# Padding small matmuls of both layers to the full array, with new orders of all engines

## The chip, the cores and the metric

One core of one Trainium2 chip runs the whole program. The metric is the device time of one execution in microseconds (us). Engines are called PE (TensorE), ACT (ScalarE), DVE (VectorE), POOL (GpSimd) and SP (SyncE); PEld is PE's loading of weights, which overlaps its matmuls.

## The reference

The input x is [32, 128, 128]: 32 sequences of 128 tokens of width 128. With it comes a context [32, 128, 96]. Two layers follow each other. Each has three parts, and after each part the running x becomes layernorm(x + part(x)). All is float32.

```
layer 0: attention      16 heads of 64, softmax(q k' / 8) v, projection + bias + x, layernorm
         cosine         v = x Wv' + bv, t = ctx Wt' + bt (both 64 wide),
                        dots(v, t) / (|v| |t|)              -> [128, 128] per sequence
         mixture        8 experts, best 2 of a softmax, capacity 256, gelu, width 512
layer 1: attention      16 heads of 64, unit-length q and k, 2 null keys and values per head,
                        a bias by distance, causal mask
         cross-attention 16 heads of 8 against the context
         mixture        8 experts, best 2, gelu, width 512
```

## The kernel before, in words

Five engines run five instruction streams that meet at semaphores. The work is cut by sequence: one sequence is one "s" of 32, a 128 x 128 tile. Stage A does layer 0's attention and cosine part and the choice of experts for all 32 sequences; stage F0 does layer 0's experts; stage D does layer 1's two attentions; stage F1 does layer 1's experts.

Stages A and D are software pipelines. Each engine has one list, `a_half(h)` or `d_half(h)`, of the pieces that it does in one half step h; `piece(h(-2))` works on sequence h - 2. The lists, one for each engine, are written out by hand, and each engine works through its list strictly in order. Some engines loop over pairs of halves, others have them unrolled (`run`, `run_straight`). A list says nothing of time: an engine that reaches a piece early waits there for its semaphores.

PSUM has eight banks. `A_ORDER` and `D_ORDER` (lines 430 and 442) say in which order PE fills banks, as (bank, name, ahead). `fill` on PE waits until the bank's earlier use has been drained; `read` on DVE or ACT waits until the bank is filled; `drained` gives it back. So the bank of a piece decides on whose copy PE waits before it may start: in D, S10 and S11 (the scores of the second eight heads) lie in banks 3 and 7, and bank 7 was last used by XP10, probabilities that ACT copies out in `p_copy(h(-2), 3)`.

PE's pieces have three shapes. Most use all 128 rows and 128 columns of the array. The scores (`a_scores` line 1930, `scores` 2110) use 64 rows, the outputs (`a_outputs` 1947, `outputs` 2138) 64 columns; in D, `x_scores` (2163) uses 32 rows and `x_outputs` (2173) 32 columns. And some small pieces are smaller than the array because their data is: in A `ctx_side` (1914) and `x1_side` (1967) make 64 columns, `dots` (1972) and `ctx_norm2` (1918) contract over 64 rows; in D `null_turn` (2132) turns a tile of 32 columns, and the last matmul of `project` (2147) contracts over the 32 null rows. A trace row shows the shape as rows*columns, for example 64*128. A float32 matmul appears as two passes (x2 for one product); a transpose by `turn` as one.

In A, PE takes the second scores of sequence h right after the outputs of sequence h - 1, and x's next tile (`a_x_turn`) two sequences ahead. SP loads x and the context two sequences ahead (`load_x`, line 497), and in the half of h = 0 it also issues layer 0's expert weights and the zeroing of two tables (lines 493 to 521) ahead of the x of sequence 3.

At the start ACT issues the loads of all small weights before its first instruction; it waits for a POOL memset (`null_zero`, line 867) before layer 1's. PE starts when eight of these loads (`c_weights`) have landed and ACT has copied two turned weights.

## Time and profile before

| what | us |
|---|---|
| median of 3 runs | 1868.07 (1866.42 to 1868.77) |
| the profiled execution: its own time | 1866.92 |
| its span, first to last instruction | 1865.1 |
| mean granted clock of PE, as a share | 0.944 |
| PE busy | 1591.2 (85%) |
| DVE busy | 1460.7 (78%) |
| ACT busy | 1253.4 (67%) |
| POOL busy | 1130.5 (61%) |

The profiled execution lies 1.15 us under the median. Stage A takes the span from about 30 to 625 us, F0 to 680, D to 1610, F1 the rest. "Busy" counts instructions that ran or stood in the engine; an instruction that waits inside the engine counts as busy. An idle time in brackets in a timeline row, as [1.42 <-ACT pT L889], is how long the engine stood before that row, and whose semaphore came last.

### The profile page before, as it was taken

To read this page: it belongs to the slowest core of one execution; us is meant where nothing else is said; L and a number is where in the kernel's file an instruction comes from. 1 tells how busy PE (TensorE), PEld (TensorE's weight loads), DVE (VectorE), ACT (ScalarE), POOL (GpSimd) and SP (SyncE) were. 2 spreads that over 40 slices of the span, in tenths; PEclk is the share of its full clock that TensorE was granted. 3 is DMA by queue.
4 is the path that set the end of the run, shared out by engine and by line. 5 is a ranking of instruction groups with operands and counts; after the bars stand their busy time and mean duration, and the time that the engine had idled before them with its cause. 6 is when DMAs were issued, how large, how long until landed. Compare 5 with 4: busy or idle time off the path is not lost.

```text
span 1865.1 us, 48448 instructions
## 1 busy us (share of the span) xinstructions
PE 1591.2 (85%) x13589; PEld 1224.2 (66%) x13590; DVE 1460.7 (78%) x4709; ACT 1253.4 (67%) x4793; POOL 1130.5 (61%) x2242
## 2 busy tenths in 40 slices
PE   3799999999997467999999999999999987598970
PEld 2688888888886355666666666666666666366650
DVE  1588898889888327898989898989898986566657
ACT  2577777777774237998988898889888886222210
POOL 3356666666666236567767766777777663366652
PEclk9899999999998679999999999999999998699995
DMA  5400000000000114000000000000000000111124
GB/s 173 103 9 15 14 14 16 16 12 15 16 14 10 57 29 147 11 17 12 16 15 12 14 15 14 12 15 17 11 15 15 14 4 7 36 50 48 49 57 120
DMA packets 76622, 58.62 MB, mean 31 GB/s; under 512 B 20928, under 2 KB 68192, under 8 KB 76256
## 3 DMA queue, kind: packets, MB, share of 16 engines
q1 hardware_dynamic: 55280, 33.11, 6.5%
q0 software_dynamic: 8448, 17.35, 4.0%
q10 hardware_dynamic: 12784, 6.94, 1.3%
q8 instruction: 39, 0.64, 0.1%
q14 instruction: 71, 0.58, 0.1%
HBM read 35.83 MB, written 19.44 MB: 30 GB/s over the span
## 4 chain that ended last, share of the span: by engine, by line
PE 35%; ACT 15%; DVE 6%; issue 4%; DMA 0%; POOL 0%; DVEq 0%; ACTq 0%; SPq 0%; POOLq 0%
PE bank L1874 9%; ACT probs L1010 8%; PE bank L2095 5%; PE bank L2169 4%; PE bank L2283 3%; PE bank L2295 3%; PE bank L2143 3%; ACT oT L1034 3%; PE bank L2116 2%; PE bank L2179 2%; DVE probs L1540 1%; ACT pT L889 1%; ACT a_wv L1033 1%; ACT a_wp L1033 1%; ACT a_wq L1033 1%
## 5 line engine op out<-in xcount | busy, mean ns | idle before, releaser
L1010 ACT ACTIVATE probs<-probs,neg_top 128x130 f32<-128x130 f32 (+1 forms) x1024 | 398.3, 405 | 2.3 <-DVE neg_top L1532 2.1
L1874 PE MATMUL bank<-ident,probs 128*128 128x128 f32 x1624 | 239.4, 279 | 42.6 <-issue 20.5
L1874 PEld LDWEIGHTS bank<-ident,probs 128*128 128x128 f32 x1624 | 189.0, 146 | 73.8 <-issue 51.5
L1010 ACT ACTIVATION_READ_ACCUMULATOR probs<-probs,neg_top 128x1 f32 x1024 | 207.6, 203 | 0.0
L902 ACT ACTIVATE probs<-bank,neg_top 128x128 f32<-128x128 f32 x512 | 181.7, 388 | 1.3 <-DVE neg_top L1169 1.3
L1152 DVE COPY pT<-bank 128x512 f32<-128x512 f32 (+2 forms) x272 | 152.4, 560 | 34.1 <-PE bank L1874 33.8
L660 POOL TENSOR_TENSOR probs<-probs,inv_sum 128x512 f32<-128x512 f32 x128 | 131.7, 1039 | 63.2 <-DVE inv_sum L1178 63.0
L889 ACT ACTIVATE pT<-bank 128x512 f32<-128x512 f32 x192 | 114.0, 594 | 51.5 <-PE bank L1874 49.5
L1152 DVE COPY oT<-bank 128x512 f32<-128x512 f32 x136 | 93.1, 684 | 70.4 <-PE bank L1952 40.6
L1128 ACT ACTIVATE o<-o 128x512 f32<-128x512 f32 x72 | 45.4, 630 | 147.4 <-DVE o L1783 147.4
L2095 PE MATMUL bank<-d_wkv,xT 128*128 128x512 f32 x256 | 137.6, 619 | 1.2 <-ACT qkT L889 0.9
L760 POOL TENSOR_TENSOR probs<-probs,inv_sum 128x512 f32<-128x512 f32 x128 | 131.4, 1047 | 4.6 <-DVE inv_sum L1559 2.8
L902 ACT ACTIVATION_READ_ACCUMULATOR probs<-bank,neg_top 128x1 f32 x512 | 117.3, 229 | 0.0
L2116 PE MATMUL bank<-qkT 64*128 64x128 f32 x1024 | 78.7, 296 | 43.6 <-ACT pT L889 41.9
L1905 PE MATMUL bank<-xT,a_wq 128*128 128x128 f32 x512 | 112.7, 302 | 1.0 <-ACT qkT L889 0.5
L1169 DVE TENSOR_REDUCE neg_top<-bank 128x4 f32<-128x512 f32 x128 | 86.3, 677 | 28.1 <-PE bank L1935 27.4
L2116 PEld LDWEIGHTS bank<-qkT 64*128 64x128 f32 x1024 | 65.9, 196 | 57.8 <-ACT pT L889 39.6
L1524 DVE TENSOR_TENSOR probs<-bank,alibi 128x512 f32<-128x512 f32 x128 | 85.8, 673 | 22.0 <-PE bank L2116 22.0
L1905 PE MATMUL bank<-xT,a_wk 128*128 128x128 f32 x512 | 100.5, 279 | 0.0
L889 ACT ACTIVATE qkT<-bank 128x512 f32<-128x512 f32 x130 | 76.1, 603 | 25.3 <-PE bank L1905 25.0
L1474 DVE TENSOR_REDUCE norm<-oT 128x8 f32<-128x512 f32 x128 | 86.8, 679 | 5.2 <-ACT oT L1034 3.8
L1905 PEld LDWEIGHTS bank<-xT,a_wq 128*128 128x128 f32 x512 | 79.1, 195 | 12.1 <-issue 7.0
(352 smaller groups left out, 4921.7 us busy)
## 6 DMA issues: line engine op xcount, KB each, us to landing
f_w<-in_L_ffn_W SPq DMA_DIRECT2D x32, 256.0 KB, 6.1
probs<-lists SPq DMA_DIRECT2D x72, 64.5 KB, 1.8
f_w<-results_of ACTq DMA_DIRECT2D x16, 256.0 KB, 3.9
ctx_in<-in_ctx SPq DMA_DIRECT2D x64, 48.0 KB, 1.8
xin<-in_x SPq DMA_DIRECT2D x32, 64.0 KB, 1.8
rows_in<-t_b SPq DMA_DIRECT2D x1, 2048.0 KB, 13.4
xin<-X SPq DMA_DIRECT2D x32, 64.0 KB, 1.9
t_b<-in_L_ffn_b SPq DMA_DIRECT2D x1, 2048.0 KB, 11.1
```

The source lines that it names most:

```text
L660: nc.gpsimd.tensor_tensor(heads, heads, inv_sum[:, g, par * 4:par * 4 + 4].unsqueeze(2).broadcast_to([128, 4, T]), ALU.mult).then_inc(norm ...
L760: nc.gpsimd.tensor_tensor(heads, heads, inv_sum[:, g, par * 4:par * 4 + 4].unsqueeze(2).broadcast_to([128, 4, T]), ALU.mult).then_inc(norm ...
L889: drained(use, name, nc.scalar.activation(out, src(b), func, **kw))
L902: done = nc.scalar.activation(probs[:, g, k, 0:T], b[:, j * T:(j + 1) * T], ACT.Exp, bias=neg_top[:, g, k:k + 1], accum_out=row_sum[:, g, ...
L1010: done = nc.scalar.activation(probs[:, unit % 2, k, first:], sims[:, unit % 2, k, first:], ACT.Exp, bias=neg_top[:, unit, k:k + 1], accum_ ...
L1152: drained(use, name, nc.vector.tensor_copy(out, src(b)))
L1169: nc.vector.tensor_reduce(neg_top[:, g, par * 4:par * 4 + 4], b[:, :].rearrange("p (j k) -> p j k", j=4), AX.X, ALU.max, negate=True).then ...
L1474: nc.vector.tensor_reduce(norm2[:, n * UNIT:(n + 1) * UNIT], squares[n % 2].rearrange("p (h d) -> p h d", d=HD), AX.X, ALU.add).then_inc(d ...
L1874: return nc.tensor.transpose(out, src, ident[0:k, 0:k])
L1905: done = nc.tensor.matmul(b[:, (2 * c + k) * T:(2 * c + k + 1) * T], w[:, (2 * n + c) * 128:(2 * n + c + 1) * 128], xT[:, s.parity * T:(s. ...
L2095: filled(DQ, f"{w}{half}", nc.tensor.matmul(b[:, :], srcT[:, s.parity * T:(s.parity + 1) * T], weights[:, at + half * BANK:at + (half + 1) ...
L2116: done = nc.tensor.matmul(banks[par][:, j * T:(j + 1) * T], qk_halves[rows, s.parity, 0, 4 * g + j, :], qk_halves[rows, s.parity, 1, 4 * g ...
```

## The change

The tensors tT, tT2, vT, vT2 grow from 64 to 128 partitions, the weights c_wvT and c_wtT from 64 to 128 columns (they now lie in the first part of o, and POOL sets that part to zero), the biases c_bv and c_bt to 128 partitions with zeros. null_p grows to 128 columns per sequence (in o too), null_pT and null_vw to 128 partitions. So `ctx_side`, `x1_side`, `dots`, `ctx_norm2`, `null_turn` and the last matmul of `project` use 128 rows and 128 columns. ACT and DVE handle the same number of elements per partition as before. All lists of A and D and both bank orders are new. ACT's loads of c_bv and c_bt move behind its other six loads and wait for POOL's memset; `a_x_turned` waits for v1 of two sequences before, `x_turned` for v0 also. Lines that are left out, the lists of DVE and POOL and ACT's in A among them, hold only new orders of the same pieces. In A, PE takes outputs(h - 2) in the half in which it takes scores(h), and turns x one sequence ahead where it was two.

```diff
@@ -226,8 +226,8 @@
-        c_wv, c_wvT, c_bv = sb("c_wv", XH, D), sb("c_wvT", 128, XH), sb("c_bv", XH, 1)
-        c_wt, c_wtT, c_bt = sb("c_wt", XH, CD), sb("c_wtT", CD, XH), sb("c_bt", XH, 1)
+        c_wv, c_bv = sb("c_wv", XH, D), sb("c_bv", 128, 1)
+        c_wt, c_bt = sb("c_wt", XH, CD), sb("c_bt", 128, 1)
@@ -241,13 +241,14 @@
+        c_wvT, c_wtT = o[:, 0, 0:128], o[0:CD, 0, 128:256]
-        tT, tT2 = sb("tT", XH, UNROLL * T), sb("tT2", XH, UNROLL * T)
-        vT, vT2 = sb("vT", XH, UNROLL, T), sb("vT2", XH, UNROLL, T)
+        tT, tT2 = sb("tT", 128, UNROLL * T), sb("tT2", 128, UNROLL * T)
+        vT, vT2 = sb("vT", 128, UNROLL, T), sb("vT2", 128, UNROLL, T)
@@ -261,7 +262,7 @@
-        null_v, null_vw = sb("null_v", 2 * HEADS, 128), sb("null_vw", 2 * HEADS, D)
+        null_v, null_vw = sb("null_v", 2 * HEADS, 128), sb("null_vw", 128, D)
@@ -308,7 +309,7 @@
-        null_p, null_pT = sb("null_p", 128, UNROLL, 2 * HEADS), sb("null_pT", 2 * HEADS, T)
+        null_p, null_pT = o[:, 0, 0:UNROLL * 128].rearrange("p (u n) -> p u n", u=UNROLL), sb("null_pT", 128, T)
@@ -426,11 +427,11 @@
-        A_ORDER = [(2, "cT", 0), (0, "P01", -1), (7, "P00", -1), (6, "P11", -1), (4, "S00", 0), (1, "S01", 0),
-                   (7, "qk2", 0), (0, "O0", -1), (6, "x1T", -2), (3, "O1", -1), (7, "S10", 0), (6, "S11", 0),
-                   (0, "vT", -2), (2, "C", -5), (5, "v1", 0), (4, "D", -2), (0, "qk0", 1), (3, "x2T", -3),
-                   (2, "Y", -1), (5, "xT", 2), (1, "L", -3), (3, "qk3", 1), (2, "tT", 0), (0, "qk1", 1), (4, "v0", 0),
-                   (1, "tnr", -1), (6, "P10", 0), (3, "tn", 0)]
+        A_ORDER = [(0, "vT", -3), (7, "O0", -2), (2, "O1", -2), (1, "D", -3), (0, "qk2", 0), (2, "v0", -1),
+                   (4, "x2T", -4), (6, "tT", -1), (0, "Y", -2), (7, "L", -4), (3, "qk0", 0), (0, "tn", -1),
+                   (4, "cT", 0), (6, "tnr", -2), (5, "P10", -1), (1, "qk1", 0), (3, "P00", -1), (0, "qk3", 0),
+                   (7, "P01", -1), (1, "S00", 0), (6, "S01", 0), (5, "C", -5), (2, "xT", 1), (0, "v1", -1),
+                   (7, "x1T", -2), (4, "S10", 0), (3, "S11", 0), (1, "P11", -1)]
@@ -439,14 +440,13 @@
-        D_ORDER = [(6, "L", -3), (3, "P11", -1), (0, "kT0", 0), (5, "qT1", 0), (2, "O0", -1), (7, "O1", -1),
-                   (5, "k1", 1), (0, "XP00", -2), (3, "PN", -1), (4, "XP01", -2), (2, "S00", 0), (1, "S01", 0),
-                   (0, "N", 0), (5, "nT", 1), (6, "k0", 1), (7, "kT1", 0), (3, "q1", 1), (6, "q0", 1), (1, "Y", -1),
-                   (7, "XP10", -2), (4, "XP11", -2), (3, "S10", 0), (7, "S11", 0), (6, "XR", -2), (2, "x4T", -1),
-                   (5, "XO", -2), (4, "qx", -1), (2, "v1", 0), (7, "kx", 0), (1, "v0", 0), (4, "X00", -1),
-                   (3, "X01", -1), (7, "Z", -2), (5, "vx", 0), (0, "P01", 0), (7, "P00", 0), (2, "xT", 2),
-                   (4, "cT", 1), (6, "qT0", 1), (5, "X10", -1), (7, "X11", -1), (2, "x5T", -2), (4, "C", -3),
-                   (1, "P10", 0)]
+        D_ORDER = [(7, "X10", -2), (0, "X11", -2), (3, "O0", -1), (5, "O1", -1), (2, "qT1", 0), (1, "qT0", 0),
+                   (7, "PN", -1), (0, "XP01", -2), (5, "kT1", 0), (1, "S00", 0), (7, "S01", 0), (5, "XP00", -2),
+                   (0, "k0", 1), (4, "Y", -1), (7, "v1", 0), (6, "nT", 1), (2, "XP11", -2), (1, "XP10", -2),
+                   (4, "S10", 0), (5, "S11", 0), (0, "q1", 1), (3, "XR", -2), (2, "x4T", -1), (1, "q0", 1),
+                   (5, "xT", 2), (7, "vx", 0), (4, "qx", -1), (3, "XO", -2), (1, "v0", 0), (3, "Z", -2), (2, "kx", 0),
+                   (4, "P00", 0), (0, "P01", 0), (6, "X00", -1), (3, "X01", -1), (5, "kT0", 1), (7, "k1", 2),
+                   (0, "cT", 1), (4, "C", -3), (6, "x5T", -2), (2, "P10", 0), (1, "N", 1), (5, "P11", 0), (6, "L", -2)]
@@ -587,6 +587,9 @@
+            nc.gpsimd.memset(c_bv[:], 0.0)
+            nc.gpsimd.memset(c_bt[:], 0.0)
+            nc.gpsimd.memset(o[:, 0, 0:256], 0.0).then_inc(consts_set, 1)
@@ -595,7 +598,7 @@
-            pool.wait_ge(consts_set, 2)
+            pool.wait_ge(consts_set, 3)
@@ -614,6 +617,7 @@
+            nc.gpsimd.memset(null_vw[:], 0.0)
...
@@ -855,12 +859,13 @@
-            act.dma_start(c_bv[:], L0_xattn_bv.rearrange("(n a) -> n a", a=1)).then_inc(c_weights, 16)
-            act.dma_start(c_bt[:], L0_xattn_bt.rearrange("(n a) -> n a", a=1)).then_inc(c_weights, 16)
+            act.wait_ge(consts_set, 1)
+            act.dma_start(c_bv[0:XH, :], L0_xattn_bv.rearrange("(n a) -> n a", a=1)).then_inc(c_weights, 16)
+            act.dma_start(c_bt[0:XH, :], L0_xattn_bt.rearrange("(n a) -> n a", a=1)).then_inc(c_weights, 16)
@@ -889,8 +894,8 @@
-            copy(SETUP, "wvT", 0, c_wvT[:], lambda b: b[:, 0:XH])
-            copy(SETUP, "wtT", 0, c_wtT[:], lambda b: b[0:CD, 0:XH])
+            copy(SETUP, "wvT", 0, c_wvT[:, 0:XH], lambda b: b[:, 0:XH])
+            copy(SETUP, "wtT", 0, c_wtT[:, 0:XH], lambda b: b[0:CD, 0:XH])
@@ -904,6 +909,8 @@
+                if s.start >= UNROLL:
+                    read(act, AQ, "v1", Seq(s.start - UNROLL, s.reg))
@@ -926,8 +933,8 @@
-                nc.scalar.activation(tT[:, at], b[0:XH, 0:T], ACT.Identity, bias=c_bt[:, 0:1])
-                drained(AQ, "tT", nc.scalar.activation(tT2[:, at], b[0:XH, 0:T], ACT.Square, bias=c_bt[:, 0:1]))
+                nc.scalar.activation(tT[:, at], b[:, 0:T], ACT.Identity, bias=c_bt[:, 0:1])
+                drained(AQ, "tT", nc.scalar.activation(tT2[:, at], b[:, 0:T], ACT.Square, bias=c_bt[:, 0:1]))
@@ -938,8 +945,8 @@
-                nc.scalar.activation(vT[:, s.parity, :], b[0:XH, 0:T], ACT.Identity, bias=c_bv[:, 0:1])
-                drained(AQ, "vT", nc.scalar.activation(vT2[:, s.parity, :], b[0:XH, 0:T], ACT.Square, bias=c_bv[:, 0:1]))
+                nc.scalar.activation(vT[:, s.parity, :], b[:, 0:T], ACT.Identity, bias=c_bv[:, 0:1])
+                drained(AQ, "vT", nc.scalar.activation(vT2[:, s.parity, :], b[:, 0:T], ACT.Square, bias=c_bv[:, 0:1]))
@@ -957,26 +964,26 @@
+                a_x_turned(h(-1))
...
-                a_x_turned(h(0))
@@ -995,7 +1002,7 @@
-            copy(NULLS, "null_vw", 0, null_vw[:], lambda b: b[0:2 * HEADS, 0:D])
+            copy(NULLS, "null_vw", 0, null_vw[0:2 * HEADS, :], lambda b: b[0:2 * HEADS, 0:D])
@@ -1015,6 +1022,7 @@
+                    read(act, DQ, "v0", Seq(s.start - UNROLL, s.reg))
@@ -1087,36 +1095,36 @@
+                o_copy(h(-2))
+                q_turned(h(-1), 0)
+                d_exps(h(-3), 3, first_four)
+                q_turned(h(-1), 1)
+                d_exps(h(-3), 3, last_four)
+                raw(h(0), 0)
+                p_copy(h(-3), 2)
+                d_exps(h(-1), 0, first_four)
+                normed_turned(h(0))
+                d_exps(h(-1), 0, last_four)
+                p_copy(h(-3), 3)
+                guessed_norms(h(0), "k")
+                raw(h(0), 3)
+                x_inverse_turned(h(-3))
+                x4_turned(h(-2))
+                raw(h(0), 2)
+                x_queries(h(-2))
+                d_exps(h(-1), 1, first_four)
+                x_turned(h(1))
+                d_exps(h(-1), 1, last_four)
+                p_copy(h(-1), 0)
+                x_keys(h(-1))
-                q_turned(h(0), 0)
+                guessed_norms(h(0), "q")
+                raw(h(1), 1)
-                q_turned(h(0), 1)
-                o_copy(h(-1))
-                p_copy(h(-2), 2)
-                raw(h(1), 1)
-                d_exps(h(-2), 3, first_four)
-                normed_turned(h(1))
-                raw(h(1), 0)
-                d_exps(h(-2), 3, last_four)
-                raw(h(1), 3)
-                raw(h(1), 2)
-                d_exps(h(0), 0, first_four)
-                guessed_norms(h(1), "k")
-                p_copy(h(-2), 3)
-                d_exps(h(0), 0, last_four)
-                x_inverse_turned(h(-2))
-                x4_turned(h(-1))
-                guessed_norms(h(1), "q")
-                x_queries(h(-1))
-                x_keys(h(0))
-                d_exps(h(0), 1, first_four)
-                d_exps(h(0), 1, last_four)
-                x_turned(h(2))
-                p_copy(h(0), 0)
...
@@ -1551,7 +1559,7 @@
-                copy(DQ, "PN", s, null_pT[:], lambda b: b[0:2 * HEADS, 0:T])
+                copy(DQ, "PN", s, null_pT[:], lambda b: b[:, 0:T])
...
@@ -1722,8 +1730,9 @@
+            nc.vector.memset(null_p, 0.0).then_inc(null_zero, 1)
-            dve.wait_ge(null_zero, 2)
+            dve.wait_ge(null_zero, 3)
@@ -1913,12 +1922,12 @@
-                filled(AQ, "tT", nc.tensor.matmul(b[0:XH, 0:T], c_wtT[:], cT[:, 0:T], start=True, stop=True))
+                filled(AQ, "tT", nc.tensor.matmul(b[:, 0:T], c_wtT[:], cT[:, 0:T], start=True, stop=True))
-                filled(AQ, "tn", nc.tensor.matmul(b[:, 0:1], tT2[:, s.parity * T:(s.parity + 1) * T], ones[0:XH, 0:1],
+                filled(AQ, "tn", nc.tensor.matmul(b[:, 0:1], tT2[:, s.parity * T:(s.parity + 1) * T], ones[:, 0:1],
@@ -1966,13 +1975,13 @@
-                filled(AQ, "vT", nc.tensor.matmul(b[0:XH, 0:T], c_wvT[:], x1T[:, s.parity, :], start=True, stop=True))
+                filled(AQ, "vT", nc.tensor.matmul(b[:, 0:T], c_wvT[:], x1T[:, s.parity, :], start=True, stop=True))
-                filled(AQ, "D", nc.tensor.matmul(b[:, T:T + 1], vT2[:, s.parity, :], ones[0:XH, 0:1], start=True, stop=True))
+                filled(AQ, "D", nc.tensor.matmul(b[:, T:T + 1], vT2[:, s.parity, :], ones[:, 0:1], start=True, stop=True))
@@ -1999,32 +2008,32 @@
+                x1_side(h(-3))
+                a_outputs(h(-2), 0)
+                a_outputs(h(-2), 1)
+                dots(h(-3))
+                a_qk(h(0), 2)
+                a_v(h(-1), 0)
+                x2_turn(h(-4))
+                ctx_side(h(-1))
+                a_project(h(-2))
+                a_route(h(-4))
+                a_qk(h(0), 0)
+                ctx_norm2(h(-1))
+                ctx_norm_row(h(-2))
+                a_p_turn(h(-1), 1, 0)
+                a_qk(h(0), 1)
+                a_p_turn(h(-1), 0, 0)
+                a_qk(h(0), 3)
-                a_p_turn(h(-1), 0, 0)
+                a_scores(h(0), 0)
+                places(h(-5), AQ, a_chosen, SOFTMAX + CHOOSING)
+                a_x_turn(h(1))
+                a_v(h(-1), 1)
+                x1_turn(h(-2))
+                a_scores(h(0), 1)
-                a_scores(h(0), 0)
-                a_qk(h(0), 2)
-                a_outputs(h(-1), 0)
-                x1_turn(h(-2))
-                a_outputs(h(-1), 1)
-                a_scores(h(0), 1)
-                x1_side(h(-2))
-                places(h(-5), AQ, a_chosen, SOFTMAX + CHOOSING)
-                a_v(h(0), 1)
-                dots(h(-2))
-                a_qk(h(1), 0)
-                x2_turn(h(-3))
-                a_project(h(-1))
-                a_x_turn(h(2))
-                a_route(h(-3))
-                a_qk(h(1), 3)
-                ctx_side(h(0))
-                a_qk(h(1), 1)
-                a_v(h(0), 0)
-                ctx_norm_row(h(-1))
-                a_p_turn(h(0), 1, 0)
-                ctx_norm2(h(0))
@@ -2133,7 +2142,7 @@
-                filled(DQ, "PN", turn(b[0:2 * HEADS, 0:T], null_p[:, s.parity, :], 128))
+                filled(DQ, "PN", turn(b[:, 0:T], null_p[:, s.parity, :], 128))
@@ -2205,46 +2214,46 @@
-                d_route(h(-3))
-                p_turn(h(-1), 1, 1)
-                qk_turn(h(0), "k", 0)
-                qk_turn(h(0), "q", 1)
+                x_scores(h(-2), 1)
-                qkv(h(1), "k", 1)
-                p_turn(h(-2), 2, 0)
+                qk_turn(h(0), "q", 1)
+                qk_turn(h(0), "q", 0)
+                qk_turn(h(0), "k", 1)
-                nulls(h(0))
+                p_turn(h(-2), 2, 0)
+                qkv(h(1), "k", 0)
+                project(h(-1))
+                qkv(h(0), "v", 1)
-                qkv(h(1), "k", 0)
-                qk_turn(h(0), "k", 1)
+                p_turn(h(-2), 3, 1)
+                p_turn(h(-2), 3, 0)
+                scores(h(0), 1)
-                qkv(h(1), "q", 0)
-                project(h(-1))
-                p_turn(h(-2), 3, 0)
-                p_turn(h(-2), 3, 1)
-                scores(h(0), 1)
+                qkv(h(1), "q", 0)
+                x_turn(h(2))
+                x_values(h(0))
+                x_queries(h(-1))
-                x_queries(h(-1))
-                qkv(h(0), "v", 1)
+                qkv(h(0), "v", 0)
+                x_project(h(-2))
-                qkv(h(0), "v", 0)
+                p_turn(h(0), 0, 0)
+                p_turn(h(0), 0, 1)
-                x_project(h(-2))
-                x_values(h(0))
-                p_turn(h(0), 0, 1)
-                p_turn(h(0), 0, 0)
-                x_turn(h(2))
+                qk_turn(h(1), "k", 0)
+                qkv(h(2), "k", 1)
-                qk_turn(h(1), "q", 0)
-                x_scores(h(-1), 1)
+                places(h(-3), DQ, chosen, CHOOSING)
-                places(h(-3), DQ, chosen, CHOOSING)
+                nulls(h(1))
+                p_turn(h(0), 1, 1)
+                d_route(h(-2))
```

## Rows read from the trace of the kernel before

**Rows 1.** Busy time by stretch: length, PE, PEld, DVE, ACT, POOL, PE clock, DMA
```profile
91.79:572.00 480.21, 480.21 (x4363) 398.62 (x4362) 422.28 (x1573) 353.14 (x1434) 308.47 (x524) 1.00 0.05 14
...
745.00:1536.00 791.00, 725.88 (x6640) 536.38 (x6638) 702.82 (x2057) 705.55 (x2757) 557.09 (x1056) 0.98 0.07 14
...
1099.27:1126.16 26.89, 24.68 (x232) 18.24 (x233) 24.65 (x73) 24.32 (x96) 19.53 (x37) 1.00 0.08 14
1126.16:1154.56 28.40, 26.19 (x232) 19.41 (x233) 23.82 (x73) 24.37 (x96) 19.52 (x37) 0.94 0.09 13
```
**Rows 2.** Timeline of PE in one half of layer 0's loop (start, duration, what)
```profile
299.66 1.16 PE L1935 MATMUL bank<-qkT 64*128 64x128 f32 x16
300.75 0.43 PE L1969 MATMUL bank<-x1T,c_wvT 128*64 128x128 f32 x2
301.12 0.39 PE L1996 MATMUL bank<-hot,upto 128*128 x2
...
303.15 0.49 PE L1905 MATMUL bank<-xT,a_wq 128*128 128x128 f32 x2
303.48 0.39 PE L1905 MATMUL bank<-xT,a_wk 128*128 128x128 f32 x2
303.70 0.39 PE L1905 MATMUL bank<-xT,a_wq 128*128 128x128 f32 x2
...
316.69 1.16 PE L1935 MATMUL bank<-qkT 64*128 64x128 f32 x16
```
**Rows 3.** Timeline of PE in two halves of layer 1's loop
```profile
1102.64 0.27 PE L1874 MATMUL bank<-ident,null_p 128*32 128x128 f32 x1
1102.75 0.60 PE L1874 MATMUL bank<-ident,probs 128*128 128x128 f32 x4
...
1110.21 0.48 PE L2152 MATMUL bank<-null_vw,null_pT 32*128 32x128 f32 x2
1110.63 1.09 PE L1874 MATMUL bank<-ident,probs 128*128 128x128 f32 x8
1113.14 1.16 PE L2116 MATMUL bank<-qkT 64*128 64x128 f32 x16 [1.42 <-ACT pT L889]
...
1114.60 1.08 PE L2179 MATMUL bank<-pT,x_vw 128*32 128x128 f32 x32
1115.61 0.49 PE L2161 MATMUL bank<-x1T,x_wq 128*128 128x128 f32 x2
...
1117.02 1.02 PE L2095 MATMUL bank<-d_wkv,xT 128*128 128x512 f32 x2
1117.97 1.16 PE L2169 MATMUL bank<-x_kT,o 32*128 32x128 f32 x16
...
1140.00 1.90 PE L2116 MATMUL bank<-qkT 64*128 64x128 f32 x16 [1.42 <-ACT pT L889]
```
**Rows 4.** Timeline of the weight loads of PE in the half of rows 2
```profile
300.75 0.19 PEld L1969 LDWEIGHTS bank<-x1T,c_wvT 128*64 128x64 f32 x2
...
303.15 0.30 PEld L1905 LDWEIGHTS bank<-xT,a_wq 128*128 128x128 f32 x2
```
**Rows 5.** Timeline of the first 70 us: the queue of SP, then PE
```profile
61.98 1.70 SPq L500 DMA_DIRECT2D xin<-in_x  x1
...
67.65 0.48 PE L1874 MATMUL bank<-ident,xin 128*128 128x128 f32 x1 [9.56 <-DMA xin<-in_x]
```
**Rows 6.** Timeline of the start: POOL, then the queue of ACT
```profile
8.48 0.19 POOL L618 MEMSET null_v<- 32x128 f32 x1
...
8.71 0.34 ACTq L868 DMA_DIRECT2D d_wq<-in_L_attn_Wq  x1
```
**Rows 7.** Timeline of ACT in the stretch of rows 3
```profile
1116.13 1.50 ACT L1073 ACTIVATE o<-bank,in_group_bq,in_group 128x128 f32<-128x128 f32 x4 [0.75 <-PE bank L2161]
```
**Rows 8.** Groups of DVE's instructions by shape, 130 to 520 us (busy, mean ns)
```profile
L1222 DVE TENSOR_SCALAR cosine<-t_norm_row,v_norm 128x128 f32<-128x128 f32 x23 | 26.2, 1140 | 0.0
...
L1193 DVE TENSOR_SCALAR t_norm_l<-ones,t_norm 128x128 f32<-128x128 f32 x23 | 6.3, 272 | 0.0
```

More of the change, by code:

```diff
@@ new lines, in a_half @@
+                a_choose(h(-4), 11)
+                cosine_norms(h(-2))
+                a_project(h(-1))
+                a_choose(h(-4), 12)
+                a_route_logits(h(-3))
+                a_inverse(h(0), 1, 1)
+                cosines(h(-2))
+                a_choose(h(-3), 0)
+                a_list_rows(h(-5), 3)
+                ctx_norm2(h(0))
+                a_choose(h(-3), 1)
+                y_norm(h(-1))
+                a_p_copy(h(0), 0)
+                a_maxima(h(1), 0, 0)
@@ L1355, in a_half @@
+                a_choose(h(-3), 2)
+                a_list_rows(h(-5), 4)
+                x1_norm(h(-1))
+                a_maxima(h(1), 0, 1)
+                a_v_copy(h(0))
+                a_list_rows(h(-4), 0)
+                a_choose(h(-3), 3)
+                a_maxima(h(1), 1, 0)
+                a_choose(h(-3), 4)
+                a_p_copy(h(0), 1)
+                a_choose(h(-3), 5)
+                x2_norm(h(-2))
                 ctx_norm_columns(h(0))
                 a_choose(h(-3), 6)
+                a_list_rows(h(-4), 1)
@@ L1676, in d_half @@
                 biased(h(0), 1, 1)
-                x_outputs(h(-2))
+                choose(h(-3), 6)
                 maxima(h(0), 1)
                 mixed(h(3))
+                x_outputs(h(-2))
+                choose(h(-3), 7)
+                summed(h(1), 3)
+                summed(h(1), 2)
                 x_project(h(-2))
-                v_copy(h(0))
+                x_values(h(0))
                 aggregate(h(-2), BACK)
+                squared_norms(h(1), "q")
+                p_copy(h(0), 0)
@@ L1703, in d_half @@
+                k_turned(h(1), 1)
+                list_rows(h(-3), 4)
+                p_copy(h(-1), 2)
                 x3_norm(h(3))
                 choose(h(-2), 0)
-                null_p_copy(h(0))
-                list_rows(h(-3), 3)
+                biased(h(1), 0, 1)
+                biased(h(1), 0, 0)
                 choose(h(-2), 1)
-                p_copy(h(-1), 2)
-                null_products(h(1))
-                list_rows(h(-3), 4)
-                summed(h(2), 1)
+                maxima(h(1), 0)
@@ L1712, in d_half @@
                 choose(h(-2), 2)
+                front_norm(h(2))
+                summed(h(2), 0)
+                front_variance(h(3))
+                project(h(0))
+                choose(h(-2), 3)
+                aggregate(h(0), MIDDLE)
+                x_inverse(h(-1))
             nc.vector.tensor_reduce(in_group[:], ident[:].rearrange("p (r a j) -> p a r j", a=4, j=XHD), AX.XY, ALU.add)\
```

146 lines of the change are left out of this document (55 added, 91 removed).

## The prediction

> **What bounds the kernel now.** I read the busy time by stage first, because the two large stages have different limits. In stage A, PE is busy for 480.21 of 480.21 us at a clock of 1.00, while DVE is busy for 88% and ACT for 74% [rows 1]. One half of A lasts 17.03 us, from one second scores to the next [rows 2], so the stretch holds 28 halves. Nothing but PE's own work sets A's pace. In stage D, PE, DVE and ACT are busy for 92%, 89% and 89% [rows 1]: three engines in lockstep, none of them full. A half of D takes 26.89 us, and some take 28.40 [rows 1].
>
> Next the timeline of PE, for what fills A. A pair of passes of a full 128 x 128 product steps on by 0.22 us (303.48 to 303.70). The first such pair behind a 64-row piece takes 0.33 (303.15 to 303.48), and `x1_side`, with 64 columns between 64-row scores and a full piece, takes 0.37 (300.75 to 301.12) [rows 2]. So PE pays when its shape changes: 0.11 us in the one place, 0.15 for two changes, or 0.07 each, in the other. I take 0.10, nearer the first, because leaving a 64-row piece for a full one is the commoner case here.
>
> Last the waits. In D the largest wait of PE stands before the second scores: 1.42 us in both halves shown, for ACT's copy of probabilities [rows 3]. In the second of these halves the scores then take 1.90 us where 1.16 is usual [rows 3], and that half has a granted clock of 0.94 [rows 1]: behind the wait the clock is for some us at 1.2 GHz where it was at 2.4. D's mean clock of 0.98, between 0.94 and 1.00 [rows 1], makes such halves about a third of all; on the timeline I count 6 among 21. Each lasts 28.40 less 26.89, or 1.5 us longer, so D loses about 0.43 per half, 13 us in 30 halves (791 us at 27.3 are 29, and the ramps count for one).
>
> **The change part by part.**
>
> Stage A, shapes. By the old list of PE, a half changes shape 14 times (scores, outputs twice with a full turn between, `x1_side`, `dots`, `ctx_side`, `ctx_norm2`). By the new one, with the four small pieces full and the outputs side by side, 6 times. Eight fewer at 0.10 are 0.8 us, and with PE never idle all of it lies on the path: 28 x 0.8 = 22 us. Bounds: 0.07 gives 16 us, 0.11 gives 25; below, nothing, if another engine takes over. The next limit is DVE, with 422.28 us busy in the stretch [rows 1], 15.0 per half, against PE's new 16.2. ACT has 12.5. The elements per partition of the copies and activations do not grow.
>
> The padding doubles the columns of two weight loads in A. The 64-column loads of a pair last 0.19 us, the 128-column ones 0.30 [rows 4], yet pairs with 0.30 of loading step on by 0.22 [rows 2], so loads run under matmuls; I add nothing. The Trainium skill speaks against the change here: "TensorE: Matmul & The Clock Gate", section LDWEIGHTS, puts a load at the number of columns over 1.2 GHz, whatever the rows. As an estimate from that page, 64 more columns on four loads are 0.21 us per half, 6 us in 28 halves if nothing hid them, and the sum would be that much higher; the trace of before hides them.
>
> Stage A, x's tile. The x of sequence 3 is issued at 61.98, behind the expert weights and tables, and PE stands 9.56 us for it at 67.65 [rows 5]. With the new list PE meets this tile one half later, so the rest of one half and most of the next stands in front of the wait. But half 0 has less to do while the first softmax runs, which takes part of it back. SP's own list is unchanged, and its x waits only for POOL's `a_biases`, which in both lists stands behind the normalising of sequence 0. Gain between 0 and 9.6; I take 6.
>
> Stage A, waits. `a_x_turned` stands on ACT behind `x1_turned`; PE makes x1's turn behind the v1 that is now waited for, so the wait is over when ACT arrives. Behind it on ACT are the exponentials of the first eight heads, on which PE's turns wait; at most they would be late by v1's own length, about 1 us like v0's [rows 3]; price 0.
>
> Start. POOL has four more memsets ahead of `null_zero`, on which ACT's loads of layer 1 hang (8.48, then 8.71) [rows 6]. Two are a column wide, one is as wide as the 0.2 us memset shown and one twice as wide [rows 6]: I take 0.5, between 0.2 and 0.8. DVE's memset of null_p before D, of the wider kind, lies beside ACT's and PE's own null work. The wait for the first memset in front of c_bv costs ACT nothing: six issues stand ahead of it, the loads of layer 1 and every ACT instruction behind it, and those wait until 8.7 anyway.
>
> Stage D, shapes. The null matmul of `project` takes 0.42 us (1110.21 to 1110.63) where a full pair takes 0.22 [rows 2, 3]; padded, it joins the product before it. `null_turn` steps on by 0.11 (1102.64 to 1102.75) [rows 3], half a full pair for its single pass, so it pays nothing now and gains nothing. The second `x_scores` stands right before the outputs, which saves one change more. Three changes at 0.10 are 0.3 us per half, 0 to 0.45.
>
> Stage D, order. The 1.42 us wait comes from bank 7: the scores follow XP10 there, which ACT copies behind four exponentials and two norms. In the new bank order S10 follows Y in bank 4, and S11 follows XP00 in bank 5, which ACT now copies ahead of the exponentials of unit 0. So this wait goes. What is late next? With 24.65 us of DVE and 24.32 of ACT in a half of 26.89 [rows 1], the lockstep can give at most 2.2 us. Y is now drained by DVE at the end of its list, `normed_turn` waits for DVE's `front_norm` behind its maxima, and the turn of P10 waits for POOL. I let a third of the wait come through, 0.47; bounds 0 and 1.9. With shorter waits I let half of the slow-clock halves go: 6.5 us of 13.
>
> Stage D, the wait for v0. `x_turned` on ACT now waits for v0, with four exponentials behind it, on whose result PE's turns wait. On PE, x_outputs and v0 stand after the queries: 1.01 and 0.95 us [rows 3]. On ACT the four scalings of the queries alone take 1.5 [rows 7], and four exponentials follow before `x_turned`. So 0; the upper bound, with v0 exposed, is 0.95 per half, 28 us.
>
> Sum, against the profiled 1866.92: 22 + 6 - 0.5 + 30 x (0.3 + 0.47) + 6.5 = 57, so 1810 us. The median of the runs lies 1.15 above the profile, so 1811; I say 1810.
>
> **The rivals.**
>
> 1. D keeps its pace: the wait for ACT goes and another of the same length takes its place, because three engines are within 0.4 us of each other [rows 1]. For it: DVE and ACT lose no work. Against it: only one large wait of PE was there. Time: 1867 - 28 = 1839.
> 2. DVE becomes A's limit. The same shape takes 1140 ns at line 1222 and 272 at line 1193 [rows 8], and in the slow place a POOL instruction runs beside it, so DVE's 15.0 us hold waits that move with the order. If DVE keeps its 2.0 us of idle time, A stays at 17.0 and only x and D remain: 1867 - 35 = 1832. The Trainium skill, "SBUF — State Buffer", section Who interferes with whom, says that DVE and POOL share a pair of ports that one of them holds for a whole instruction; these two rows agree.
> 3. D falls to its floor of about 24.7: 30 x 2.2 + 13 + 28 = 107, so 1760.
> 4. Slower: the slow clock. If the new order of D holds one wait of more than 1.42 us in every half, as at v0 or `normed_turn`, and the clock falls behind each, 21 more halves pay 1.5 us, 32 in all, and the wait itself adds, say, the 0.95 of v0, 28. Less A's 28 that is 1867 + 32 = 1899. It decides from a half of D about 0.9 us longer than the old mean of 27.3, 28.2.
> 5. The change does not do what it says: the 0.10 us are not the price of a shape but of the order of operands, A stays, and D's lockstep takes the rest: 1863 to 1867.
>
> **How the numbers follow.** The forecast has 0.50, rival 1 0.19, rival 2 0.10, rival 3 0.08, rival 4 0.08, rival 5 0.05. About 0.2% (3.7 us) is what a measurement of this kernel tells from no change. Faster by more: 0.50 + 0.19 + 0.10 + 0.08 = 0.87; slower 0.08; same 0.05. The range goes from 1770, where A has its upper bound and D most of rival 3, to 1856, where A gains 0.4 us per half, 11 in all, and nothing else comes; rivals 4 and 5 and half of 3 lie outside, 0.17 in all.
>
> **What would show it.** Right: halves of A of 16.2 us with PE still at 100%; `x1_side` and `ctx_side` stepping on by 0.22; no 9.56 us wait for x; the last matmul of `project` at 0.22; halves of D below 26.3 and fewer with a clock under 1.00. Wrong: idle time of PE in A that ends with DVE, which is rival 2; a wait of PE in D of over 1.4 us in each half, and a clock of 0.94 throughout, which is rival 4; or unchanged steps at padded pieces, which is rival 5.

## The result and the profile after

The changed kernel takes 1811.93 us (1811.16 to 1816.18) where the kernel before takes 1868.42: a ratio of 0.9698, 95% interval 0.968 to 0.9715. The prediction was 1810. Its profiled execution has a span of 1809.7 us, 55.4 less than before. The total is near; the parts are not where I put them. From the two timelines of PE, by points that both kernels pass:

| stretch | before, us | after, us | gained |
|---|---|---|---|
| start to first scores of sequence 3 | 91.79 | 81.26 | 10.5 |
| from there to F0's first product (28 halves of A and its tail) | 544.19 | 508.85 | 35.3 |
| F0's first product to the first `x_queries` of D | 98.12 | 96.02 | 2.1 |
| first to last `x_queries` (31 halves of D) | 837.93 | 831.52 | 6.4 |
| from there to F1's first product | 43.51 | 41.77 | 1.7 |
| F1 | 249.56 | 250.28 | -0.7 |

Busy time by stretch in the changed kernel, for [rows 1]: A, D, and two halves of D.

```profile
90.00:550.00 460.00, 455.31 (x4410) 398.16 (x4408) 405.01 (x1651) 345.87 (x1449) 326.17 (x542) 1.00 0.05 15
740.00:1500.00 760.00, 677.55 (x6419) 519.13 (x6419) 704.28 (x1996) 680.38 (x2650) 537.40 (x1014) 0.99 0.07 14
1090.43:1117.75 27.32, 24.27 (x231) 18.46 (x231) 25.41 (x73) 24.52 (x96) 19.67 (x38) 1.00 0.08 14
1117.75:1144.88 27.13, 23.76 (x229) 18.01 (x227) 25.01 (x73) 24.10 (x96) 19.18 (x38) 1.00 0.08 14
```

In A PE is still busy for 99%. A half now lasts 15.79 us (one first row of `dots` to the next: 308.36, 324.15), not 17.03: 1.24 less. In D most halves last 27.1 to 27.3: the undisturbed half of before took 26.89 [rows 1], so these are longer, while the halves at a clock of 0.94 are gone up to 1390 us. Over the loop the mean half is 27.27 (763.07 to 1390.23, 23 halves) where it was 27.31. D kept its pace. DVE's own work grew: the 73 instructions that kept it busy for 24.65 us in the undisturbed half of before [rows 1] now take 25.41 in the first half shown, and 25.4 on average over the loop.

PE in one half of A, for [rows 2] (start, duration):

```profile
308.36 0.49 PE L1983 MATMUL bank<-tT,vT 128*128 128x128 f32 x2
...
310.77 0.39 PE L1925 MATMUL bank<-cT,o 96*128 96x128 f32 x2
310.99 1.95 PE L1968 MATMUL bank<-a_wp,oT 128*128 128x128 f32 x16
312.78 0.29 PE L1993 MATMUL bank<-c_wg,x2T 128*128 128x8 f32 x2
...
313.90 0.28 PE L1930 MATMUL bank<-ones,tT 128*128 128x1 f32 x2
314.04 0.29 PE L1883 MATMUL bank<-ident,ctx_in 128*96 128x128 f32 x1
...
321.93 0.39 PE L1978 MATMUL bank<-x1T,o 128*128 128x128 f32 x2
322.25 1.97 PE L1961 MATMUL bank<-pT,v 128*64 128x128 f32 x32
324.15 0.49 PE L1983 MATMUL bank<-tT,vT 128*128 128x128 f32 x2
```

The padded `ctx_side` steps on by 0.22 us (310.77 to 310.99), the price of a full pair, with 128 columns of weights to load. Its loads begin 0.11 us ahead of its matmuls and run beside them:

```profile
310.66 0.30 PEld L1925 LDWEIGHTS bank<-cT,o 96*128 96x128 f32 x2 [0.29 <-issue]
```

The padded `x1_side` (L1978) steps on by 0.32, not by the 0.22 that the prediction named as a sign: the 64-column outputs now stand right behind it, so a change of shape is left there. The long wait for x [rows 5] has shrunk to 0.32:

```profile
67.33 0.33 PE L1883 MATMUL bank<-ident,xin 128*128 128x128 f32 x1 [0.32 <-DMA xin<-in_x]
```

What D waits for now is on another engine than the one I watched. First a line of DVE's waits between 800 and 1450 us (in total, times, longest), then one of DVE and some of POOL in the half that begins at 1090.43:

```profile
DVE x L1451 <- POOL d_rstd L714: 34.8, 23, 3.2
```

```profile
1115.54 0.35 DVE L1451 TENSOR_SCALAR x<-y,d_mean_var,d_rstd 128x128 f32<-128x128 f32 x1 [1.40 <-POOL d_rstd L714]
```

```profile
1107.15 0.18 POOL L788 TENSOR_TENSOR pool_waits<-ones 1x1 f32<-1x1 f32 x1 [2.23 <-DVE list_to L1647]
1107.51 1.10 POOL L790 DMA_INDIRECT lists<-staged_x,list_to  x1 [0.17 <-issue]
1108.91 0.98 POOL L790 DMA_INDIRECT lists<-staged_x,list_to  x1 [0.30 <-issue]
1109.92 0.74 POOL L779 TENSOR_TENSOR staged_x<-x,ones 128x256 f32<-128x256 f32 x1
...
1112.23 1.03 POOL L726 DMA_INDIRECT picked<-rows_out,picked_row  x1 [0.49 <-issue]
1113.57 0.97 POOL L726 DMA_INDIRECT picked<-rows_out,picked_row  x1 [0.30 <-issue]
1114.56 0.20 POOL L711 TENSOR_TENSOR d_var_eps<-d_mean_var,eps 128x1 f32<-128x1 f32 x1
1114.84 0.57 POOL L714 TENSOR_TENSOR d_rstd<-d_var_eps,minus_half 128x1 f32<-128x1 f32 x1
```

POOL stands 2.23 us for `list_to`, then issues the two transfers of `spread_rows` (L790), does `keep` (L779 and two more, 1.3 us) and `pick` (up to L726, with two transfers), and only then the `d_rstd` of x4's normalisation, for which DVE stands 1.40 us. DVE is busy for 25.41 of the 27.32 us, so this wait is most of what it has left.

### The profile page after: what moved, and what is told of

The parts are those of the page before. It is cut to its first block, busy times and chain, and to the rows that moved or that the text cites. A ratio compares the mean times of both kernels' runs of the same rounds, so it can differ in the third digit from the quotient of the medians.

```text
span 1809.7 us, 48585 instructions
## 1 busy us (share of the span) xinstructions
PE 1532.3 (85%) x13589; PEld 1217.4 (67%) x13590; DVE 1460.8 (81%) x4710; ACT 1244.1 (69%) x4793; POOL 1138.9 (63%) x2246
## 4 chain that ended last, share of the span: by engine, by line
PE 19%; DVE 18%; issue 13%; POOL 8%; DMA 1%; ACT 1%; DVEq 0%; POOLq 0%; SPq 0%; ACTq 0%
PE bank L1883 5%; PE bank L2304 4%; PE bank L2292 3%; PE bank L2178 3%; DVE probs L1548 2%; POOL picked L726 2%; DVE summed L1462 2%; DVE x L1451 2%; DVE probs L1532 2%; DVE neg_top L1540 2%; POOL lists L790 2%; POOL d_rstd L714 1%; DVE neg_top L1555 1%; POOL staged_x L779 1%; DVE norm L1482 1%
## 5 line engine op out<-in xcount | busy, mean ns | idle before, releaser
L1883 PE MATMUL bank<-ident,probs 128*128 128x128 f32 x1624 | 252.8, 280 | 47.0 <-issue 19.6
L664 POOL TENSOR_TENSOR probs<-probs,inv_sum 128x512 f32<-128x512 f32 x128 | 135.1, 1065 | 36.1 <-DVE inv_sum L1186 35.3
L1160 DVE COPY oT<-bank 128x512 f32<-128x512 f32 x136 | 99.4, 731 | 36.0 <-PE bank L1883 27.8
L907 ACT ACTIVATION_READ_ACCUMULATOR probs<-bank,neg_top 128x1 f32 x512 | 112.3, 219 | 0.0
L1914 PE MATMUL bank<-xT,a_wq 128*128 128x128 f32 x512 | 105.9, 289 | 4.2 <-ACT probs L907 2.5
L1548 DVE TENSOR_SCALAR probs<-bank 128x512 f32<-128x512 f32 x128 | 87.4, 684 | 13.5 <-PE bank L2178 9.4
L2125 PE MATMUL bank<-qkT 64*128 64x128 f32 x1024 | 74.6, 284 | 18.0 <-DVE null_pT L1160 17.8
L833 POOL DMA_INDIRECT results_of<-v,t_row x72 | 72.8, 1011 | 19.6 <-issue 10.9
```

The lines of the kernel that those rows point to most:

```text
L664: nc.gpsimd.tensor_tensor(heads, heads, inv_sum[:, g, par * 4:par * 4 + 4].unsqueeze(2).broadcast_to([128, 4, T]), ALU.mult).then_inc(norm ...
L907: done = nc.scalar.activation(probs[:, g, k, 0:T], b[:, j * T:(j + 1) * T], ACT.Exp, bias=neg_top[:, g, k:k + 1], accum_out=row_sum[:, g, ...
L1160: drained(use, name, nc.vector.tensor_copy(out, src(b)))
L1548: drained(DQ, f"X{g}{par}", nc.vector.tensor_scalar(sims[:, g, par * 4:par * 4 + 4, NNULL:], b[:, :].rearrange("p (j k) -> p j k", j=4), l ...
L1883: return nc.tensor.transpose(out, src, ident[0:k, 0:k])
L1914: done = nc.tensor.matmul(b[:, (2 * c + k) * T:(2 * c + k + 1) * T], w[:, (2 * n + c) * 128:(2 * n + c + 1) * 128], xT[:, s.parity * T:(s. ...
```

## The experiments

**Layer 0 narrow again (a_unpadded).** Orders and banks of the changed kernel, the four small products 64 wide.

```diff
-matmul(b[:, 0:T], c_wtT[:], cT[:, 0:T], ...)
+matmul(b[0:XH, 0:T], c_wtT[:, 0:XH], cT[:, 0:T], ...)
...
```

> The changed kernel with the four small products of layer 0 (x1_side, dots, ctx_side, ctx_norm2) 64 wide again; orders and banks stay new. Theory, shapes cost PE time: five changes more per half at 0.10 us (dots one, ctx_side two, ctx_norm2 two), 0.5 us, so halves of A of 16.3 us where the changed kernel has 15.79, and 28 of them are 14 us: about 1826. Rival, the step is the price of the order of operands and the padding does nothing: halves of 15.8 us and 1812. Either way PE stays busy throughout A.

1831.53 us, ratio 0.9807 (0.9791 to 0.9824). Halves of A take 16.48 us, 0.69 more, and 28 of them 19 us. PE in one such half, to be held against the rows of the changed kernel above:

```profile
320.64 0.43 PE L1925 MATMUL bank<-cT,o 96*64 96x128 f32 x2
321.00 2.05 PE L1968 MATMUL bank<-a_wp,oT 128*128 128x128 f32 x16
322.89 0.29 PE L1993 MATMUL bank<-c_wg,x2T 128*128 128x8 f32 x2
...
324.10 0.38 PE L1930 MATMUL bank<-ones,tT 64*128 64x1 f32 x2
324.41 0.31 PE L1883 MATMUL bank<-ident,ctx_in 128*96 128x128 f32 x1
```

The narrow piece steps on by 0.36 us (0.22 padded) and the projection behind it by 1.89 (1.79 padded): both the way in and the way out cost, and the way out is charged to the next row. `ctx_norm2` steps on by 0.31 (0.14 padded). Shapes cost time; five changes cost 0.69, or 0.14 each, not 0.10. PE is busy for all of 240 to 500 us in both kernels, so this is PE's own time.

**Padding alone (pad_only).** The changed kernel with the five order lists and the banks of before in both layers.

> The changed kernel's padding with the orders and banks of the kernel before, in both layers. Theory, shapes cost PE time: by steps of the trace of before, x1_side 0.15 us, v1 ahead of dots with dots and the row of ones 0.35, ctx_side with the pair behind it 0.25, ctx_norm2 0.17, together 0.9 us per half, halves of A of 16.1 us; at 0.10 per change it would be 0.7 and 16.3. 28 halves: 20 to 26 us. D's null product 0.2 us per half at most, 0 to 6 us. Time 1836 to 1848. Rival, the new order alone made A faster: halves of A stay at 17.0 and the time at 1862 to 1868.

1852.15 us, ratio 0.9919 (0.9903 to 0.9936): 15 us, less than the 20 to 26 expected. The third to fifth half of A take 16.04 to 16.11 us, 0.91 to 0.98 less than before; by the old list of PE the padding takes seven changes away, so 0.13 to 0.14 each. But from the seventh half on they take 16.51. PE's only line of waits in A:

```profile
PE bank L1926 <- DVE y L1208: 6.6, 24, 0.4
```

`ctx_side` stands 0.26 us in each half for a bank that DVE has not drained, and the pair before it runs 0.17 longer. With the old orders PE now waits for DVE: rival 2's mechanism, in part. DVE alone is not the limit, as it is busy for 15.4 us of the 16.51 and stands 0.4 in most halves for PE and for ACT; the engines hold each other up. In the kernel before DVE is busy for 15.1 us of a half of A, in the two kernels with the new orders for 14.1, with the same number of instructions. Together with a_unpadded, a half of A takes:

| | narrow | padded |
|---|---|---|
| orders of before | 17.02 | 16.51 |
| new orders | 16.48 | 15.79 |

The padding alone and the orders alone give 0.5 us in each half of A, both together 1.24. D's halves are 26.9 with some of 28.3, as before.

**Layer 1's null row narrow again (d_unpadded).** The changed kernel with the null row of layer 1 32 wide.

```diff
-matmul(b[:, 0:D], null_pT[:], null_vw[:], ...)
+matmul(b[:, 0:D], null_pT[0:2 * HEADS, :], null_vw[0:2 * HEADS, :], ...)
...
```

> The changed kernel with the null row of layer 1 32 wide again; orders and banks stay new. The prediction's term, 0.2 to 0.3 us per half on PE's path: 6 to 9 us more in 30 halves, 1818 to 1821. Theory formed from the trace of the changed kernel: D's half of 27.2 us is now set by DVE and POOL (DVE stands 1.4 us for POOL's d_rstd and is busy for nearly all the rest, while PE has about 2.5 us idle in a half), so 0.2 us more on PE changes nothing: 1812, within 2 us.

1810.07 us, ratio 0.9696 (0.9681 to 0.9711), that of the changed kernel. The 0.2 us on PE are real (the product steps on by 0.42 narrow and by 0.23 padded) and worth nothing while DVE and POOL set D's half.

**POOL's list in D.** Five kernels move `keep`, the middle `d_rstd` or both among four steps that follow each other in the changed list: `spread_rows`, `keep` | `pick`, the middle `d_rstd` (the bar is the end of the half).

The edit of keep_first; the other four move the same calls.

```diff
+                keep(h(-2))
                 spread_rows(h(-3))
-                keep(h(-2))
```

| kernel | order in POOL's list | us | half of D |
|---|---|---|---|
| changed kernel | spread, keep, pick, rstd | 1811.93 | 27.1 to 27.3 |
| keep_first | keep, spread, pick, rstd | 1764.80 | 25.1, 25.4, some of 26.3 |
| middle_first | spread, keep, rstd, pick | 1862.43 | 27.6, 27.9 and 30 |
| keep_middle | keep, spread, rstd, pick | 1866.91 | 27.9 and 30 to 33 |
| keep_last | spread, pick, rstd, keep | 1789.48 | 26.3, 26.5 |
| pick_only | spread, pick, keep, rstd | 1807.99 | 27.0, 27.2 |

> The changed kernel with two steps of POOL in layer 1 changed over: keep ahead of spread_rows instead of behind it. Theory, POOL is late with d_rstd of the middle normalisation because spread_rows waits 2.2 us for list_to and then keep (1.4 us) and pick stand ahead of it: keep then runs in the 2.2 us, d_rstd comes 1.4 us earlier, the 1.4 us for which DVE stands in each half go, and a half of D falls from 27.2 to about 26.0 us (not below 25.4, which is what DVE is busy): 30 halves, about 1776, 1765 to 1790. Rival, PE, DVE and ACT are in lockstep and another wait of the same length takes its place: halves of 27.2 and 1812.

> The changed kernel with POOL's middle d_rstd ahead of pick in layer 1, keep left where it is. Theory, what costs 1.4 us per half is the place of that d_rstd in POOL's list and nothing else about keep: two indirect transfers of 1 us each no longer stand ahead of it, DVE's wait goes and a half falls to 25.3 to 26.0: 1760 to 1785. Rival, keep_first gained because spread_rows and its transfers were moved: halves of 27.0 or more, 1800 or more.

> The changed kernel with both: keep ahead of spread_rows, and the middle d_rstd ahead of pick. Theory, with keep_first DVE is busy for 25.3 of 25.3 us in most halves, so d_rstd still earlier gives only what the 6 halves of 26.3 lose, 6 us at most: 1758 to 1766. Rival, the picks come too late for DVE behind it: slower than keep_first's 1765 by over 5 us.

> The changed kernel with keep moved behind both pick and the middle d_rstd: both come 1.4 us earlier, as in keep_first, but keep comes later instead of earlier. Theory, what sets D's half in the changed kernel is that POOL reaches pick and the middle d_rstd 1.4 us late behind list_to, spread_rows and keep: halves of 25.1 to 26.4 as in keep_first, 1760 to 1772. Rival, keep itself had to be early: halves of 26.5 or more, 1790 or more.

> The changed kernel with keep moved between pick and the middle d_rstd: pick comes 1.4 us earlier, that d_rstd comes when it came. Theory, in the changed kernel DVE stands for d_rstd and pick is just in time, so pick alone brings nothing: halves of 27.1 to 27.3, 1808 to 1816. Rival, the transfers of pick are what is late and d_rstd is not: halves near 25.4, under 1775.

keep_first is faster than both kernels: ratio to the kernel before 0.9445 (0.9425 to 0.9465), 47 us under the changed kernel. The wait for `d_rstd` goes from the ordinary halves, and none of its length takes its place. The time is just under the 1765 to 1790 expected; DVE's own work is shorter too: 24.68 us in the half shown below, where the changed kernel has 25.41. pick_only (0.968, 0.9654 to 0.9706) confirms that `pick` alone was not late. middle_first (0.9974, 0.9959 to 0.999) refuted its theory; keep_middle (0.9974, 0.9955 to 0.9993) went as its rival said, for the same reason. DVE's largest wait in middle_first, between 800 and 1400 us:

```profile
DVE summed L1462 <- DMA picked<-rows_out,picked_row: 48.7, 21, 2.8
```

DVE's aggregate for x4 stands at the end of its list, so in middle_first POOL waits 1.17 us for it ahead of `pick`, and its transfers come 2.3 us too late in each half. The `d_rstd` is short, but `pick` must not stand behind it. keep_last (0.9574, 0.955 to 0.9598) came out at the edge of its rival's range: in an ordinary half of either kernel DVE stands for nothing over 0.3 us, yet its halves are 1.1 us longer than keep_first's. Of keep_first, then of keep_last: the busy time of a half (length, PE, PEld, DVE, ACT, POOL), the group of the first `summed` on DVE (busy, mean ns), and this instruction in one half with POOL's next; for keep_last also x's normalisation after x4, with POOL's `keep`.

```profile
1042.63:1067.76 25.13, 23.86 (x230) 18.48 (x230) 24.68 (x73) 24.25 (x96) 19.44 (x38) 1.00 0.10 15
...
L1462 DVE SCALAR_TENSOR_TENSOR summed<-picked,picked_w,X 128x128 f32<-128x128 f32 x21 | 10.0, 476 | 0.0
...
1043.13 0.34 DVE L1462 SCALAR_TENSOR_TENSOR summed<-picked,picked_w,X 128x128 f32<-128x128 f32 x1
...
1043.26 2.17 POOL L764 TENSOR_TENSOR probs<-probs,inv_sum 128x512 f32<-128x512 f32 x2
```

```profile
1042.00:1068.30 26.30, 23.97 (x230) 18.45 (x231) 25.84 (x73) 24.26 (x96) 19.41 (x37) 1.00 0.09 15
...
L1462 DVE SCALAR_TENSOR_TENSOR summed<-picked,picked_w,X 128x128 f32<-128x128 f32 x20 | 24.2, 1209 | 0.0
...
1049.54 0.72 POOL L779 TENSOR_TENSOR staged_x<-x,ones 128x256 f32<-128x256 f32 x1
1049.69 0.65 DVE L1451 TENSOR_SCALAR x<-y,d_mean_var,d_rstd 128x128 f32<-128x128 f32 x1
...
1053.00 1.22 DVE L1462 SCALAR_TENSOR_TENSOR summed<-picked,picked_w,X 128x128 f32<-128x128 f32 x1
...
1053.03 2.08 POOL L764 TENSOR_TENSOR probs<-probs,inv_sum 128x512 f32<-128x512 f32 x2
```

DVE does the same 73 instructions and is busy 1.16 us longer. The first `summed` takes 0.34 us where it starts 0.13 us ahead of a POOL instruction, and 1.22 where it starts 0.03 us ahead of one. That is 0.88 of the 1.16. The other 0.3 is the normalisation: 0.65 beside `keep`, where keep_first and the changed kernel (1115.54) have 0.35. So the rival's point, that `keep` has to be early, holds in part. DVE sets D's half in both kernels, and in these rows the length of its work goes with what POOL does beside it.

**The copy of null_pT earlier (null_copy_early).** Edited from keep_first.

```diff
+                null_p_copy(h(0))
                 o_copy(h(0))
                 list_rows(h(-3), 2)
-                null_p_copy(h(0))
```

> keep_first with DVE's copy of null_pT moved ahead of its copy of oT, on which PE stands 0.7 us in each half of keep_first. Theory, in keep_first DVE is busy for all of a half and sets it, so this wait of PE costs nothing: 1762 to 1768, halves of 25.1 and 25.4 as before. Rival, PE's wait is on the path: 0.5 us per half, 15 us, 1750.

1781.22 us, 0.9534 (0.951 to 0.9558): slower than keep_first by 16 us, which neither side expected. PE's 0.7 us wait is gone; the first `summed` now takes 1203 ns on average as in keep_last, 0.73 us more per half, and halves take 26.1 to 26.3.

**Out of POOL's way (mixed_later).** Edited from keep_first.

```diff
                 maxima(h(0), 1)
-                mixed(h(3))
...
                 inverse(h(0), 1)
+                mixed(h(3))
```

> keep_first with DVE's mixed (the two summed instructions) moved from behind the second maxima to behind inverse, to a place where POOL runs only short instructions. Theory: in keep_first DVE sets D's half, and its own work is longer where a long POOL instruction runs beside it: the two summed take 1.35 us there and 2.23 in keep_last and null_copy_early, which is why these two are 0.9 to 1.1 us per half slower without waiting for anything. Beside short ones the pair takes 0.8 to 0.9 us: 0.5 us less per half, halves of 24.7 to 24.9, 1745 to 1755. Rival, a long POOL instruction meets the pair in the new place too: it takes 1.35 or more, 1760 to 1790.

1841.33 us, 0.9847 (0.9829 to 0.9864). Both sides missed. DVE's pair still takes 1.31 us; x's normalisation takes 339 ns on average instead of 760, so DVE has less to do, but PE now waits for `hot`, which DVE's `choose(h(-3), 8)` makes right behind `mixed`:

```profile
PE bank L2005 <- DVE hot L1269: 37.2, 22, 1.7
```

Undisturbed halves take 26.4, and most others 28.8 to 30.7. The rival was right that a long POOL instruction meets the pair there too (the two take 0.30 and 1.01 us), but not about the time.

**The x of sequence 3 (x3_early).** The kernel before, with SP's expert weights and list setting one half later.

```diff
-                if h.reg is None and h.start == 0:
+                if h.reg is None and h.start == 1:
                     load_mixture(0, L0_ffn_W1, L0_ffn_W2)
```

> The kernel before, with only SP's list changed: the expert weights and the setting of lists to zero are issued one half later, behind the load of the x of sequence 3 instead of ahead of it. The prediction's term: of PE's 9.56 us wait for this x, 6 us are gained, 0 to 9.6: 1862. Theory from the trace of the changed kernel, in which the scores of sequence 3 come 10.5 us earlier and 0.6 of it at the very start: 9 to 10 us, 1858. Rival: the first halves have other waits of the same length behind it, gain under 3 us, 1865 or more.

1863.10 us, 0.9963 (0.9951 to 0.9976). By its time alone this looks like the 6 us of the prediction; the trace says that the rival's mechanism is at work. The wait did not go, it moved to the next x:

```profile
80.86 0.47 PE L1874 MATMUL bank<-ident,xin 128*128 128x128 f32 x1 [7.80 <-DMA xin<-in_x]
```

Setting the lists holds SP's queue for 16 us wherever it stands (59.29 to 75.62 here). 1.8 us of the wait went, and 1.9 us came from PE's first turn of x, at 28.41 instead of 30.28, in a start that this kernel does not change. By the two profiles the kernel gains 4.7 us, by the medians 6.2, in a kernel whose runs of before reach from 1865.02 to 1873.74.

**Layer 1's bank 7 (s11_bank0).** The kernel before, with one entry of its bank list changed.

```diff
-(3, "S10", 0), (7, "S11", 0), (6, "XR", -2)
+(3, "S10", 0), (0, "S11", 0), (6, "XR", -2)
```

> The kernel before, with one bank of layer 1 changed: S11 in bank 0 behind N instead of bank 7 behind XP10, so that the second scores no longer wait for ACT's copy of probabilities (1.42 us in each half). The prediction's step: a third of the wait comes through, 14 us, and half of the slow-clock halves go, 6.5: about 1847. Rival 1 of the prediction: another wait of the same length takes its place, halves stay at 26.9, and at most the slow-clock halves go, 0 to 13 us: 1855 to 1868. All of the wait gained would be 30 x 1.42 + 13: 1813.

1868.90 us, 0.9999 (0.9989 to 1.001). The 1.42 us wait for ACT is gone from PE's list of waits; the undisturbed halves take 26.64 where they took 26.87, a sixth of it; and some halves take 28.1 or 29.7. Part of the rest is DVE's own work: 25.27 us in the first half below, 24.65 in the undisturbed half of before [rows 1], for 73 instructions in both. One undisturbed half, one long one, four microseconds within it, and all of PE's waits in the long one:

```profile
1010.72:1037.38 26.66, 25.12 (x234) 18.34 (x230) 25.27 (x73) 24.24 (x96) 19.57 (x39) 1.00 0.07 14
1037.38:1067.08 29.70, 28.18 (x233) 21.52 (x229) 25.61 (x73) 24.42 (x96) 19.48 (x39) 0.89 0.07 13
1046.00:1050.00 4.00, 4.00 (x21) 4.00 (x21) 2.93 (x7) 2.13 (x9) 2.82 (x5) 0.50 0.00 0
...
PE bank L1874 <- DVE x L1443: 0.6, 1, 0.6
PE bank L1874 <- DVE probs L1540: 0.3, 1, 0.3
PE bank L1874 <- DVE v L1152: 0.3, 1, 0.3
PE bank L2095 <- ACT normedT L889: 0.2, 1, 0.2
```

The clock is at 1.2 GHz (0.50) for these 4 us, behind waits of 0.3 us; the only wait of 0.6 in this half comes at its end.

## Why the prediction was right or wrong

- **A, shapes: right in kind, the size off.** The step that failed is the price of 0.10 us. I read `x1_side`'s 0.15 as the price of two changes; part of the way out of a narrow piece is charged to the row behind it. At 0.14, from two pairs of kernels that differ in the padding alone (0.69 for five, 0.91 to 0.98 for seven), eight changes are 1.12 of the 1.24 us measured; where the other 0.12 come from is open. The term was 22 us; 28 x 1.24 is 34.7, outside its upper bound of 25.
- **A, weight loads: right.** Padded pairs step on by 0.22 us, so nothing is exposed. The 6 us that I estimated from the Trainium skill, "TensorE: Matmul & The Clock Gate", section LDWEIGHTS, would need the loads exposed; the trace shows them under the matmuls.
- **A, DVE as the limit (rival 2): not with the new orders, in part with the old.** The prediction took DVE's 15.0 us per half as fixed; with the new orders it is 14.1. So the orders are worth more than their shape changes: with them PE does not wait for DVE, 15.79 against 16.51.
- **A, the x of sequence 3: right in kind, the size low.** The wait went from 9.56 to 0.32, 9.2 us where the term was 6 and its bound 9.6; with what the first halves and the start gave, this stretch is 10.5 shorter. The cause is PE's list, which wants each x one half later: PE turns this x at the same time as before (67.33, 67.65), pad_only with the old list still stands 9.74 us for it, and moving SP's list took 1.8 off the wait.
- **Start: not to be told.** PE's first turn of x came at 30.28 before, 29.67 after and 28.41 in x3_early, more scatter than the 0.5 us at issue.
- **The added waits: right.** ACT's waits in A and in the loop of D name neither v1 nor v0.
- **D, shapes and order: wrong.** 23 us were forecast from 0.3 + 0.47 per half, and the half did not get shorter. The shapes' 0.2 us are there on PE and worth nothing (d_unpadded). The step that failed is the third of the wait that was to come through. I asked which of PE, DVE and ACT would be late next and gave a third of the wait to PE. What was late was POOL, by the place of two steps in its list, and rival 1 happened: the wait for ACT (1.42) went, and DVE's wait for `d_rstd` (1.40) took its place. I also took DVE's 24.65 us as fixed; with the same instructions it is 25.4 in the new order, 0.7 of the 2.2 us that I gave the lockstep. s11_bank0 shows the same from the other side: without the wait, and with the old order, a sixth comes through.
- **D, slow clock: the gain came, the reason fell.** All such halves went up to 1390 us, not half of them, and the others are 0.3 us longer. That a wait of 1.42 us is what makes the clock fall is not borne out: in the kernel before it falls behind one of the two such waits shown [rows 3] and not behind the other, it falls behind waits of 0.3 in s11_bank0, and does not in the ordinary halves of the changed kernel, where PE stands up to 1.19 us. It also falls in middle_first, where PE stands 3.19 us. What decides it is open.
- **The sum.** That 1810 came out near is luck: A and x gave 18 us more than their terms (45.9 against 27.5, start included) and D gave 23 less than its 29.6; the ramps gave 3 that had no term. The forecast that described this run was rival 1 with a larger A.
